# Queries and keys stored in padded parts, v evictions on VectorE, and fewer quantiser levels beside the projections

## The chip, the core and the metric

One of the eight cores of a Trainium2 chip runs the whole kernel. The metric is the device time of one execution in microseconds (us). TensorE is called PE, VectorE DVE, ScalarE ACT, GpSimd POOL, and SyncE SP; "SPq" in a trace row is SyncE's queue of DMA issues.

## The reference

The input x has 4 sequences of 512 tokens with 512 features, all in float32. The layer computes

```
q, k, v = x @ wq.T + bq, x @ wk.T + bk, x @ wv.T + bv     # 32 heads of 16
scores  = einsum("bshd,bstd->bsht", q, k) / 4             # per token: heads against heads, 32 x 32
context = einsum("bsht,bstd->bshd", softmax(scores), v)
x1      = layernorm(x + context)
dq(w)   = NF4 code nearest to w / absmax of its block of 64, times absmax
h       = silu(x1 @ dq(w1).T) * (x1 @ dq(w2).T)           # 1376 hidden features
out     = layernorm(x1 + h @ dq(w3).T)
```

So attention mixes the 32 heads of one token, not tokens, and the three feed-forward weights are quantised and dequantised on the chip.

## The kernel before

The order of work on every engine is written out by hand; engines meet in semaphores alone. There are three stages.

**Projections** (16.6 to 170 us). x is cut into 4 blocks of 512 tokens. For each block PE computes 12 tiles of 128 features x 512 tokens, four each of queries, keys and values (`project`, L1007), counted by `tau` from 0 to 47. Float32 products are made of three matmuls on a high and a low half (`three`, L949), 12 matmuls a tile, into three PSUM banks in turn. The bias is added as ACT evicts a tile, to one of five `qk_p` slots (`queries_keys`, L818) or four `v_t` slots (`values`, L827). SP then stores the tile to DRAM (L599, L604). A slot is free for ACT once its store has landed, and a bank is free for PE once the tile three before is evicted (`psum_free`, L413). The tiles of the next x block are transposed on PE at the 8th to 11th tile of a block; ACT makes the high half (`high`, L789), DVE the low half (`low`, L1194), and PE waits for both at the next block's first tile.

**Attention** (170 to 340 us). Tokens are taken in 8 half blocks of 256 (`hb`), each in 4 groups of 64 tokens (`G` from 0 to 31). A half block needs its queries and keys with the 16 head dimensions on partitions, token by token; that rearrangement is made by the loads, eight DMAs each for queries and keys (`load_side`, L429), of 16 partitions x 32 heads x 32 tokens, so in pieces of 128 B. `q_st` and `k_st` rows are 36 elements apart for 32 tokens (`KS`, L59). A group is then 64 small matmuls on PE (`scores`, L1024), maximum and subtraction on DVE, exponential on ACT, a transposition on DVE, `values` on PE, an eviction on ACT, `back` on PE and `context` on ACT. After eight groups a block's context is added to x on DVE (`add_context`, L1226), with the moments of the layernorm two groups later (`moments`, L1242); ACT normalises (`norm_1`, L856), and PE, ACT and DVE turn the result over for the next stage.

**Feed forward** (from 340 us), bound by the matmuls of `gate_up` and `down`.

The quantiser runs through all stages. 19 units of weights pass 15 levels each; a level is one activation on ACT (`steep`, L785, three `nf_y` buffers) and one minimum-maximum on DVE (`lift`, L1188 and L1184). How many levels stand at which point is written in lists: `LV_P` for each `tau`, `LV_A` for each `G`, `LV_T` and `LV_F` after. DVE runs three further small steps for the next unit at levels 6 to 8 of a unit. In `LV_P` are 78 levels before, in `LV_A` 39.

SP's queue takes the stores in the order of `tau`, with the loads for half blocks 0 and 1 between those of the last block (L609), and in attention, at group 3 of a half block, the queries of the one after the next, and at groups 0 and 1 the keys of the next (L638 to L643). PE waits for both at the first group of a half block (L1027, L1028).

## Time and profile before

Three runs took 755.57, 755.37 and 754.63 us, median 755.37. The profiled execution took 755.57 us, of which the profile's span is 753.8 us.

| engine | busy us | share of the span | instructions |
|---|---|---|---|
| PE | 680.4 | 90% | 5818 |
| DVE | 590.4 | 78% | 810 |
| ACT | 475.8 | 63% | 652 |
| POOL | 108.7 | 14% | 98 |

The 16 DMA engines moved 92.90 MB in 132,850 packets, 90,256 of them under 512 B. The share of DMA is the time that packets took over that of 16 engines. A row of the timeline gives the start and the time of an instruction (of several where it ends in x and a number), what it writes and reads, and in brackets how long its engine stood idle before it and which instruction ended that. PE counts as busy while its pipelined matmuls overlap, so the distance between starts tells its pace.

### The profile page before, as it was taken

How to read it: one execution, taken by the hardware profiler on the slowest of the kernel's cores; microseconds unless marked ns; L12 is line 12 of the kernel's file. 1: busy time of each engine (PE TensorE's matmuls, PEld its weight loads, DVE VectorE, ACT ScalarE, POOL GpSimd, SP SyncE). 2: the span in 40 equal slices, each digit the busy share in tenths (PEclk: the TensorE clock that was granted, in tenths of full speed). 3: DMA queues.
4: the chain of work that ended last, by engine and by line, in shares of the span. 5: the costliest groups of instructions: out<-in, count | busy, mean ns of one | idle time of the engine just before them, and what ended most of it. 6: DMA issues, size and time to landing. Idle time of an engine off the chain costs nothing.

```text
span 753.8 us, 14539 instructions
## 1 busy us (share of the span) xinstructions
PE 680.4 (90%) x5818; PEld 556.7 (74%) x5818; DVE 590.4 (78%) x810; ACT 475.8 (63%) x652; POOL 108.7 (14%) x98
## 2 busy tenths in 40 slices
PE   4969999998986968758999999999999999999983
PEld 3858878787875857647888788888887888888761
DVE  2458999899997997967978998998778885544386
ACT  2559989886845647458638788886657673342134
POOL 0105411231101010101101121111110201000022
PEclk9989999999997988968999999999999999999995
DMA  9934237765684686728023542013313101330447
GB/s 213 231 113 155 98 125 190 175 175 132 108 126 79 178 145 160 198 83 311 1 113 140 194 116 85 17 56 103 140 33 130 63 1 30 138 117 13 158 121 167
DMA packets 132850, 92.90 MB, mean 123 GB/s; under 512 B 90256, under 2 KB 111760, under 8 KB 131504
## 3 DMA queue, kind: packets, MB, share of 16 engines
q1 hardware_dynamic: 131648, 89.88, 43.3%
q10 hardware_dynamic: 1136, 2.10, 1.2%
q8 instruction: 46, 0.75, 0.4%
q14 instruction: 20, 0.16, 0.1%
HBM read 58.07 MB, written 33.88 MB: 122 GB/s over the span
## 4 chain that ended last, share of the span: by engine, by line
PE 54%; DVE 24%; issue 9%; DMA 5%; ACT 5%; POOL 1%; SPq 0%; DVEq 0%; POOLq 0%; ACTq 0%
DVE nf_acc L1188 12%; PE ps_s L950 8%; PE ps_s L952 8%; PE ps_s L951 8%; PE ps_p L950 7%; PE ps_p L952 7%; PE ps_p L951 7%; DMA queries_keys<-qk_p 2%; PE ps_s L1033 2%; ACT nf_y L785 2%; DVE prob L1217 2%; DVE smax L1213 2%; DMA wst<-in_L_attn_wk 2%; PE ps_p L1059 1%; DVE y_tmp L1236 1%
## 5 line engine op out<-in xcount | busy, mean ns | idle before, releaser
L1188 DVE SCALAR_TENSOR_TENSOR nf_acc<-nf_y,nf_acc 128x1024 f32<-128x1024 f32 (+4 forms) x266 | 316.7, 1191 | 35.5 <-ACT nf_y L785 23.6
L785 ACT ACTIVATE nf_y<-nf_w,bound_b 128x1024 f32<-128x1024 f32 (+4 forms) x285 | 286.6, 1048 | 3.7 <-DVE nf_acc L1188 3.3
L705 POOL TENSOR_TENSOR nf_w<-nf_w,nf_rec 128x1024 f32<-128x1024 f32 (+4 forms) x19 | 44.4, 2336 | 308.5 <-DVE nf_rec L1172 308.5
L1322 DVE TENSOR_TENSOR silu<-silu,ps_s 128x512 f32<-128x512 f32 (+1 forms) x44 | 30.1, 685 | 74.5 <-PE ps_s L952 74.4
L950 PE MATMUL ps_p<-x_hl,w_hl 128*128 128x512 f32 x192 | 78.1, 407 | 8.9 <-DVE w_hl L1206 6.3
L950 PE MATMUL ps_s<-x_hl,f_ha 128*128 128x512 f32 x192 | 75.0, 391 | 1.6 <-DVE f_la L1206 1.6
L952 PE MATMUL ps_p<-x_hl,w_hl 128*128 128x512 f32 x192 | 76.3, 397 | 0.0
L951 PE MATMUL ps_p<-x_hl,w_hl 128*128 128x512 f32 x192 | 76.2, 397 | 0.0
L932 ACT ACTIVATE hid_hl<-silu 128x512 fp32r<-128x512 f32 (+1 forms) x44 | 27.8, 632 | 76.1 <-DVE silu L1322 76.1
L952 PE MATMUL ps_s<-x_hl,f_la 128*128 128x512 f32 x192 | 74.8, 390 | 0.0
L951 PE MATMUL ps_s<-x_hl,f_ha 128*128 128x512 f32 x192 | 74.8, 390 | 0.0
L925 ACT ACTIVATE silu<-ps_s 128x512 f32<-128x512 f32 (+1 forms) x44 | 26.2, 597 | 72.1 <-PE ps_s L952 71.9
L1033 PE MATMUL ps_s<-k_st,q_st 32*32 32x64 f32 x2048 | 66.2, 291 | 2.4 <-issue 2.4
L712 POOL TENSOR_TENSOR nf_acc<-nf_acc,nf_max 128x1024 f32<-128x1024 f32 (+4 forms) x19 | 37.1, 1955 | 211.3 <-DVE nf_acc L1188 211.3
L1033 PEld LDWEIGHTS ps_s<-k_st,q_st 32*32 32x32 f32 x2048 | 58.1, 136 | 8.8 <-issue 8.6
L950 PE MATMUL ps_s<-x_hl,f_hb 128*128 128x512 f32 (+1 forms) x160 | 62.4, 390 | 0.0
L952 PE MATMUL ps_s<-x_hl,f_lb 128*128 128x512 f32 (+1 forms) x160 | 62.4, 390 | 0.0
L951 PE MATMUL ps_s<-x_hl,f_hb 128*128 128x512 f32 (+1 forms) x160 | 62.4, 390 | 0.0
L837 ACT ACTIVATE prob<-prob 128x512 f32<-128x512 f32 x32 | 20.2, 630 | 62.6 <-DVE prob L1217 62.6
L950 PEld LDWEIGHTS ps_p<-x_hl,w_hl 128*128 128x128 f32 x192 | 36.6, 191 | 17.7 <-issue 7.0
L1050 PE MATMUL ps_p<-v_bd,probT 128*32 128x68 f32 x1024 | 37.9, 302 | 8.6 <-DVE probT L1223 4.9
L950 PEld LDWEIGHTS ps_s<-x_hl,f_ha 128*128 128x128 f32 x192 | 36.1, 188 | 9.8 <-issue 2.4
(108 smaller groups left out, 1187.4 us busy)
## 6 DMA issues: line engine op xcount, KB each, us to landing
x_hl<-x_parts SPq DMA_DIRECT2D x10, 2048.0 KB, 8.3
queries_keys<-qk_p SPq DMA_DIRECT2D x32, 256.0 KB, 3.4
x_parts<-x_st SPq DMA_DIRECT2D x16, 512.0 KB, 3.6
nf_w<-in_L_ffn_w SPq DMA_DIRECT2D x24, 256.0 KB, 3.1
dequantised<-nf_acc SPq DMA_DIRECT2D x10, 512.0 KB, 2.7
v_blocks<-v_t SPq DMA_DIRECT2D x16, 256.0 KB, 3.2
k_st<-queries_keys SPq DMA_DIRECT2D x64, 64.0 KB, 3.8
v_bd<-v_blocks SPq DMA_DIRECT2D x32, 128.0 KB, 3.5
```

The lines of the kernel that those rows point to most:

```text
L705: pool.tensor_tensor(v, v, nf_rec[0:p, 0:w // QBLOCK].unsqueeze(2).to_broadcast([p, w // QBLOCK, QBLOCK]), ALU.mult).then_inc(s_nnorm, 1)
L712: pool.tensor_tensor(acc, acc, nf_max[0:p, u % 2, 0:w // QBLOCK].unsqueeze(2).to_broadcast([p, w // QBLOCK, QBLOCK]), ALU.mult).then_inc(s ...
L785: act.activation(nf_y[0:p, at % NY, 0:w], nf_w[0:p, u % 2, 0:w], ACT.Identity, bias=bound_b[0:p, i:i + 1], scale=STEEP).then_inc(s_ny, 1)
L925: act.activation(silu[0:rows, s % 2], ps_s[0:rows, 0], ACT.Silu).then_inc(s_silu, 1)
L932: act.activation(hid_hl[0:rows, s % 2, 0], silu[0:rows, s % 2], ACT.Copy).then_inc(s_hh, 1)
L950: pe.matmul(dst, wh, rh, start=start, stop=False)
L951: pe.matmul(dst, wh, rl, start=False, stop=False)
L952: return pe.matmul(dst, wl, rh, start=False, stop=stop)
L1033: t = pe.matmul(ps_s[32 * q:32 * q + 32, G % 2, J2 * H * i:J2 * H * (i + 1)], q_st[hb % 2][rows, :, n], k_st[hb % 2][rows, :, :, n].rearra ...
L1050: t = pe.matmul(ps_p[32 * j:32 * j + 32, G % 2, a * MV:(a + 1) * MV], probT[:, G % 2, i], v_bd[hb % 2][:, :, token], start=True, stop=True)
L1188: dve.scalar_tensor_tensor(out=acc, in0=y, scalar=float(NF4[i + 1]), in1=acc, op0=ALU.min, op1=ALU.max).then_inc(s_nacc, 1)
L1322: dve.tensor_tensor(h, h, ps_s[0:rows, 1], ALU.mult).then_inc(s_hid, 1)
```

## The change

Five things change.

1. The tensor for queries and keys in DRAM gets the order of the attention stage, with 36 elements a head of which 4 are padding. ACT evicts a tile into rows of 36, and the store takes it apart: 16 pieces of 144 B a partition. GpSimd clears the padding of `qk_p` once, first of all.
2. The loads then read whole rows: the queries of a half block are one DMA of 128 rows, the keys still eight DMAs, of 16 rows of 4608 B.
3. Two of the eight key loads go to the place of the query load, the other six stay in two groups, three each.
4. The v tiles are evicted by DVE (`value`) rather than by ACT (`values`, L827), before the levels of the same `tau`.
5. `LV_P` has two levels less in each of the last three blocks (72 in all), `LV_A` has one more at groups 10, 14, 18, 22, 26 and 30 (45 in all).

```diff
-    qk_d = nc.dram_tensor("queries_keys", [2, NBK, E, BK], F32, kind="Internal").ap()
+    qk_d = nc.dram_tensor("queries_keys", [2, NHB, Q4, J2, D, H, KS], F32, kind="Internal").ap()
-    LV_P = [0, 0, 0, 1, 2, 2, 2, 1, 2, 2, 2, 2] + [2, 2, 2, 2, 2, 1, 2, 2, 2, 2, 1, 2] * (NBK - 1)
+    LV_P = [0, 0, 0, 1, 2, 2, 2, 1, 2, 2, 2, 2] + [2, 2, 1, 2, 2, 1, 2, 2, 1, 2, 1, 2] * (NBK - 1)
-        LV_A[8 * b + 10:8 * b + 15] = [1, 1, 1, 1, 1]
+        LV_A[8 * b + 11:8 * b + 14] = [1, 1, 1]
-        qk_p = sb("qk_p", [P, NQK, BK], F32, proj)
+        qk_p = sb("qk_p", [P, NQK, 2 * Q4 * J2, KS], F32, proj)
...
-        def load_side(eng, i, hb, a):
-
-            (q, j), (b, e) = divmod(a, J2), divmod(hb, 2)
-            rows, t0 = slice(32 * q + D * j, 32 * q + D * j + D), TB * e + TI * q + TN * j
-            home = q_st[hb % 2][rows, :, 0:TN] if i == 0 else k_st[hb % 2][rows, j, :, 0:TN]
-            eng.dma_start(home, qk_d[i, b].rearrange("(d h) t -> d h t", h=H)[:, :, t0:t0 + TN]
-                          ).then_inc((s_ldq, s_ldk)[i][hb % 2], 16)
-
-        def load_queries(eng, hb, which=range(Q4 * J2)):
-            for a in which:
-                load_side(eng, 0, hb, a)
+        def load_queries(eng, hb):
+            eng.dma_start(q_st[hb % 2].rearrange("p h n -> p (h n)"),
+                          qk_d[0, hb].rearrange("q j d h n -> (q j d) (h n)")).then_inc(s_ldq[hb % 2], 16)
 
         def load_keys(eng, hb, which=range(Q4 * J2)):
             for a in which:
-                load_side(eng, 1, hb, a)
+                q, j = divmod(a, J2)
+                eng.dma_start(k_st[hb % 2][32 * q + D * j:32 * q + D * j + D, j].rearrange("d h n -> d (h n)"),
+                              qk_d[1, hb, q, j].rearrange("d h n -> d (h n)")).then_inc(s_ldk[hb % 2], 16)
...
+            sp.wait_ge(s_pad, 1)
...
-                    sp.dma_start(qk_d[i, b, P * m:P * m + P], qk_p[:, n % NQK]).then_inc(s_stq[n % NQK], 16)
+                    sp.dma_start(qk_d[i, 2 * b:2 * b + 2, :, :, Q4 * m:Q4 * m + Q4].rearrange(
+                        "e q j r h n -> (r h) (e q j) n"), qk_p[:, n % NQK]).then_inc(s_stq[n % NQK], 16)
...
                     load_queries(sp, hb + 2)
+                    load_keys(sp, hb + 2, range(0, 2))
                 if g < 2 and 0 < hb < NHB - 1:
-                    load_keys(sp, hb + 1, range(4 * g, 4 * g + 4))
+                    load_keys(sp, hb + 1, range(2 + 3 * g, 5 + 3 * g))
...
+            pool.memset(qk_p[:, :, :, TN:], 0.0).then_inc(s_pad, 1)
...
-                act.activation(qk_p[:, n % NQK], ps_p[:, tau % 3], ACT.Identity, bias=bias[:, i, m:m + 1]
-                               ).then_inc(s_qh, 1)
-
-            def values(n):
-                b, m = divmod(n, KC)
-                tau = 3 * KC * b + 2 * KC + m
-                act.wait_ge(s_proj, tau + 1)
-                wait(act, s_stv[n % NV], 16 * (n // NV))
-                act.activation(v_t[:, n % NV], ps_p[:, tau % 3], ACT.Identity, bias=bias[:, 2, m:m + 1]
-                               ).then_inc(s_vev, 1)
+                act.activation(qk_p[:, n % NQK, :, 0:TN], ps_p[:, tau % 3].rearrange("p (a n) -> p a n", n=TN),
+                               ACT.Identity, bias=bias[:, i, m:m + 1]).then_inc(s_qh, 1)
...
-                else:
-                    values(KC * b + m)
...
-                    pe.wait_ge(s_ldq[hb % 2], 16 * Q4 * J2 * (hb // 2 + 1))
+                    pe.wait_ge(s_ldq[hb % 2], 16 * (hb // 2 + 1))
...
+            def value(n):
+                b, m = divmod(n, KC)
+                tau = 3 * KC * b + 2 * KC + m
+                dve.wait_ge(s_proj, tau + 1)
+                wait(dve, s_stv[n % NV], 16 * (n // NV))
+                dve.tensor_scalar(v_t[:, n % NV], ps_p[:, tau % 3], bias[:, 2, m:m + 1], None, ALU.add
+                                  ).then_inc(s_vev, 1)
...
+            dve.wait_ge(s_bias, 16 * 3 * Q4)
             for tau in range(3 * KC * NBK):
+                b, k = divmod(tau, 3 * KC)
+                i, m = divmod(k, KC)
                 for key in P_TURNS.get(tau, []):
                     low(key)
+                if i == 2:
+                    value(KC * b + m)
                 lift(LV_P[tau])
```

## Rows read from the trace of the kernel before

**Rows 1.** Stretches: length, busy of PE, PEld, DVE, ACT, POOL; PEclk, DMA share, GB/s.
```profile
67.00:103.00 36.00, 34.69 (x160) 28.30 (x159) 33.71 (x31) 32.78 (x39) 15.93 (x13) 1.00 0.44 154
250.00:280.00 30.00, 26.21 (x676) 21.99 (x672) 29.05 (x52) 13.80 (x22) 2.92 (x2) 0.90 0.76 155
430.00:500.00 70.00, 70.00 (x326) 57.66 (x325) 64.54 (x69) 59.59 (x74) 12.57 (x5) 1.00 0.28 89
```

**Rows 2.** Timeline of ACT in the projections: start, us, instruction, idle before.
```profile
117.51 0.69 ACT L824 ACTIVATE qk_p<-ps_p,bias 128x512 f32<-128x512 f32 x1
...
120.30 0.69 ACT L824 ACTIVATE qk_p<-ps_p,bias 128x512 f32<-128x512 f32 x1 [1.06 <-PE ps_p L952]
```

**Rows 3.** Timeline of PE at the ends of blocks 1 and 2.
```profile
98.05 0.39 PE L952 MATMUL ps_p<-x_hl,w_hl 128*128 128x512 f32 x1
98.28 0.39 PE L950 MATMUL ps_p<-x_hl,w_hl 128*128 128x512 f32 x1
...
100.43 0.47 PE L950 MATMUL ps_p<-x_hl,w_hl 128*128 128x512 f32 x1 [1.31 <-DVE x_hl L1206]
...
137.03 0.47 PE L950 MATMUL ps_p<-x_hl,w_hl 128*128 128x512 f32 x1 [1.02 <-DVE x_hl L1206]
```

**Rows 4.** Timeline of the start: PE, SyncE's queue, ACT.
```profile
8.28 1.09 PE L964 MATMUL ps_t<-ident,wst 128*128 128x128 f32 x4 [8.28 <-DMA wst<-in_L_attn_wq]
...
21.55 26.35 SPq L599 DMA_DIRECT2D queries_keys<-qk_p  x8
...
40.10 0.69 ACT L824 ACTIVATE qk_p<-ps_p,bias 128x512 f32<-128x512 f32 x1 [4.23 <-DMA queries_keys<-qk_p]
...
49.43 0.77 PE L950 MATMUL ps_p<-x_hl,w_hl 128*128 128x512 f32 x1 [6.26 <-DVE w_hl L1206]
```

**Rows 5.** Timeline at the first group of half block 3.
```profile
208.25 6.58 SPq L434 DMA_DIRECT2D k_st<-queries_keys  x8
...
217.67 2.07 PE L1033 MATMUL ps_s<-k_st,q_st 32*32 32x64 f32 x64 [2.38 <-issue]
...
219.80 0.69 DVE L1213 TENSOR_REDUCE smax<-ps_s 128x16 f32<-128x512 f32 x1 [1.33 <-PE ps_s L1033]
```

**Rows 6.** Timeline of DVE in attention: its longer idle times.
```profile
240.75 1.23 DVE L1188 SCALAR_TENSOR_TENSOR nf_acc<-nf_y,nf_acc 128x1024 f32<-128x1024 f32 x1 [1.76 <-ACT nf_y L785]
...
258.08 0.69 DVE L1213 TENSOR_REDUCE smax<-ps_s 128x16 f32<-128x512 f32 x1 [0.54 <-PE ps_s L1033]
...
329.81 1.29 DVE L1188 SCALAR_TENSOR_TENSOR nf_acc<-nf_y,nf_acc 128x1088 f32<-128x1088 f32 x1 [1.82 <-ACT nf_y L785]
```

**Rows 7.** Stretches with one DMA kind each: query loads, q/k store, v store.
```profile
182.00:184.00 2.00, 2.00 (x61) 1.80 (x63) 2.00 (x2) 0.82 (x1) 0.00 (x0) 1.00 0.63 98
104.50:106.50 2.00, 2.00 (x10) 1.64 (x9) 1.82 (x4) 1.97 (x3) 0.00 (x0) 1.00 0.34 131
63.00:64.50 1.50, 1.50 (x8) 1.17 (x7) 1.50 (x3) 1.46 (x3) 0.00 (x0) 1.00 0.50 175
```

**Rows 8.** Tiles `qk_p` and `k_st`: issues, clearing, key landing (ns min/median/max; landing us).
```profile
L599 SPq DMA_DIRECT2D queries_keys<-qk_p x32: 319/430/2377, 21.6 to 163.3; - x32
...
L434 SPq DMA_DIRECT2D k_st<-queries_keys x64: 538/628/2160, 119.4 to 298.9; - x64
L750 POOL MEMSET k_st<- x2: 2028/2035/2042, 85.0 to 86.9; 128x2304 f32 x2
...
DMA to landing us min/median/max: 2.9/3.8/4.8
```

**Rows 9.** Levels by shape: projections' DVE and ACT, attention's DVE; opening level; one subtraction.
```profile
L1188 DVE SCALAR_TENSOR_TENSOR nf_acc<-nf_y,nf_acc 128x1024 f32<-128x1024 f32 x56 | 76.9, 1374 | 16.2 <-ACT nf_y L785 13.2
L785 ACT ACTIVATE nf_y<-nf_w,bound_b 128x1024 f32<-128x1024 f32 x60 | 66.2, 1145 | 1.7 <-DVE nf_acc L1188 1.7
L1188 DVE SCALAR_TENSOR_TENSOR nf_acc<-nf_y,nf_acc 128x1088 f32<-128x1088 f32 x24 | 31.0, 1291 | 4.2 <-ACT nf_y L785 3.6
272.88 0.71 DVE L1184 TENSOR_SCALAR nf_acc<-nf_y 128x1088 f32<-128x1088 f32 x1
99.60 0.68 DVE L1206 TENSOR_TENSOR x_hl<-ps_s,x_hl 128x512 fp32r<-128x512 f32 x1
```

More of the change, by code:

```diff
@@ L323, in layer_kernel @@
         s_kzero = sem("s_kzero")
+        s_pad = sem("s_pad")
         s_x = [sem(f"s_xin{b}") for b in range(NBK)]
```

## The prediction

> **What bounds the kernel now.** I read the stretches of the timeline first [rows 1]. From 430 us on TensorE never rests (70.00 of 70.00 us) and nothing that the change touches runs there, except that it starts when the stages before it end. So the question is by how much the projection stage (16.6 to 170 us) and the attention stage (170 to 340 us) move their ends.
>
> In the projection stage three engines are nearly full at once: in 67 to 103 us, one block of twelve projections, PE has 34.69 of 36, VectorE (DVE) 33.71 and ScalarE (ACT) 32.78 [rows 1]. Which of them decides is told by the waits. Undisturbed, the evictions of ACT stand 2.80 us apart and ACT waits 1.06 us for the matmuls ahead of one of them: the pace is that of PE [rows 2]. PE itself waits three times for more than a moment [rows 3]: 2.3 us in two waits for the low half of x (`x_hl`), 1.31 us before 100.43 and 1.02 before 137.03, at the block ends, because DVE subtracts late, and 6.3 us once for `w_hl`, near 43 us. That last one begins in the DMA queues: the first store of queries and keys is issued at 21.55 us and lands only near 40 us, behind the loads of x. ACT has five `qk_p` slots, so its sixth eviction stands 4.23 us until that landing; it then runs its queue in order, DVE gets its operands late, and PE resumes at 49.43 us [rows 4].
>
> In the attention stage DVE decides. In 250 to 280 us it is busy 29.05 of 30 us while PE has 26.21 [rows 1]. Its idle time stands in few places, and they are what the change can use: 1.33 us at 218.5 us, where it waits for scores that PE began 2.38 us late [rows 5]; 0.54 us at 257.5 us; and about 1.8 us once in each of three blocks, while ACT normalises the block and has not yet made the next `nf_y` [rows 6]. The 2.38 us of PE are marked "issue", since no compute engine released them. The step there is the first score group of a new half block, which needs the eight key loads; SyncE's queue issues these from 208.25 to 214.83 us, and with the 3.8 us to landing of such a load that ends when PE starts, 217.67 us. This happens at one boundary of the seven, the other load bursts end ahead of the scores.
>
> **The store and load of queries and keys.** Number of small packets first. Before, 64 + 64 loads of 512 packets of 128 B (65,536), and 32 stores of 128 packets of 2 KB. After, 32 stores of 128 x 16 = 2,048 packets of 144 B (65,536), and 8 + 64 loads in rows of 4.6 KB (2,048 in all). The small packets are not removed, they change sides: out of the loads of the attention stage, into the stores of the projection stage. What does a store of 144 B packets take? No row shows one. A packet's time is share x 16 engines x size / rate. The row of key and query loads gives 0.63 x 16 x 128 / 98 = 13.2 ns for 128 B; the one of v stores 0.50 x 16 x 1024 / 175 = 46.8 ns for 1 KB; that of q/k stores 0.34 x 16 x 2048 / 131 = 85 ns for 2 KB [rows 7]. A line through the two stores gives 8.6 ns + 37.3 ns per KB, 14 ns for 144 B, and at 128 B it meets the row of the loads, so I take 14 ns: 128 packets on each DMA engine are 1.8 us a store, against 128 x 85 / 16 = 0.68 us now. Bounds: from below the 13.2 ns of the 128 B loads (1.7 us), from above the 46.8 ns of the 1 KB stores (6.0 us a store). Between ends so far apart I go by the line, since it meets the row nearest in size.
>
> Against supply: of the 36 us of a block the packets now take 0.44, 15.8 us [rows 1], of which 8 x 0.68 = 5.4 us are these stores; with 14 ns it becomes 10.4 + 8 x 1.8 = 24.8 us, and it fits, also against the 2.80 us between two evictions. In the start, where it can't hide, the sixth eviction waits for the first store to drain behind the loads: 1.8 - 0.68 = **+1.1 us** on PE's resumption (+1.0 to +5.3 at the bounds; the following evictions need a store per 3 us, which 1.8 us keeps). The issue on SyncE's queue grows too: 430 ns for a 128-packet store, 628 ns for a 512-packet load [rows 8], so 0.5 ns a packet and near 1.4 us for 2,048; 8 a block are 11 us of a queue that saves four bursts of 8 loads in this stage. Behind a store in that queue stand the loads of `nf_w` and the stores of v and of dequantised weights; they have a unit of 15 levels of lead. The row of 128 B loads shows no penalty over the line [rows 7], but it is of reads from HBM. The Trainium skill, "DMA: Bandwidth & Descriptors", section Specifications, says that below 512 B the DMA engines work by read-modify-write and miss their full rate; by that rule the small writes could cost twice the line's 14 ns, 3.6 us a store, and the sum would be that of rival C instead of A.
>
> The loads: eight key loads of 16 rows and one query load per half block. The 2.38 us wait at 215 us goes; two key loads move to the slot of the queries (after the same wait on the last scores of that buffer), the other six stay in the two slots after. What is late next at 215.29 us is DVE, see below. The new clearing of the pads on GpSimd (320 elements a partition; 2304 take 2.04 us [rows 8], so some 0.3 us) stands ahead of the identity, which PE wants at 8.28 us when its first weights land [rows 4]; it is hidden by that, and would cost 0.3 us bare.
>
> **Evictions of v on DVE, fewer levels beside the projections.** 16 x 0.69 us [rows 2] leave ACT and come to DVE. Six levels leave the stage, at 1.37 us on DVE (mean in this stage) and 1.15 on ACT each [rows 9]. No row has an eviction on DVE; its subtraction on a 128x512 tile takes 0.68 us [rows 9], and I take the 0.69 of ACT (at 1.2, the price of a level of twice the width, four a block would cost 2.0 us more and eat the gain below; nothing near it is quicker). Per block DVE exchanges 2 x 1.37 = 2.7 us for 4 x 0.69 = 2.8: even. ACT gets 2.8 + 2.3 = 5 us of air. That ends the lag with which it makes the high half of x, and DVE the low: the subtraction now follows v's eviction of the tenth projection and two levels, 0.7 + 2.7 + 0.7 = 4.1 us after that projection's end, and PE needs it two projections and a transposition of x later, some 6 us. So the two waits for `x_hl` go: **-2.3 us** (0 to -3.5: the pace of 2.80 us is PE's own, and no more than some tenths of lag in the first third of a block are left to win). The danger is that a v eviction holds DVE until PE has finished, with the levels queued behind it; PE's three banks leave 5.6 us before that returns to it.
>
> **Six more levels beside attention.** They are of the 1088-wide unit: five at 1.29 us and one opening level at 0.71 [rows 9], 7.2 us of DVE where DVE decides. Three stand at the group in which the moments were just taken, where DVE idles for ACT's next level, 1.76 us in the first block and 1.82 in the third [rows 6]; ACT makes the additional `nf_y` ahead, since before that exponential it waits for DVE. They are free: -3.6. The other three stand four groups earlier. In block 0 the 1.33 us at the missing keys absorb one, which is what the quicker load buys; in block 1 the 0.54 us take a part; in block 2 nothing. 7.2 - 3.6 - 1.3 - 0.5 = **+1.8 us** (bounds: -1 if PE's 2.38 us come through in full and more of the levels hide; +7.2 if nothing hides).
>
> **The sum.** -2.3 + 1.1 + 1.8 = +0.6 us. Against the profiled execution's own time, 755.57 us (span 753.8), 756.2; the median of the runs shown is 755.37, 0.2 below that run, so 756.0 there. What a measurement can tell from no change is 0.2%, 1.5 us: no change.
>
> **Rivals.**
> A, my forecast, is the sum, 753.9 to 756.9 us: 0.34.
> B: faster. PE loses more to the late engines than its waits name. The pace is 2.80 us [rows 2], while twelve matmuls at the 0.227 us between two starts near 98 us [rows 3] would be 2.72; if ACT's air gives that back in half of the 34 remaining projections, it is 1.4 us, with 0.7 of lag; and if all of the 2.38 us arrive, the attention costs 0.6. -2.3 - 2.1 + 1.1 + 0.6 = -2.7: 752.7 us. Against it: with ACT idle the 2.80 remain. 0.32.
> C: slower, the small writes. From (36 - 10.4) / 8 = 3.2 us a store (25 ns a packet) on, the DMA engines, not PE, set the pace of the projection stage. At twice the line's price, 28 ns, as if the memory handled each such write two times, a block takes 10.4 + 8 x 3.6 = 39.2 us of them instead of 36: +3.2 in each of four blocks, +2.9 in the start and +1.8 in attention are 755.4 + 17.5 = 773 us. At the upper bound, 6.0 us a store, it would be 58.4 us a block and some 850 us in all. For it: no row has such a write, the smallest store packet here is 1 KB. Against it: the line, and the room up to 25 ns. 0.18, of which 0.03 lie near the upper bound.
> D: slower, the levels. DVE's idle time shrinks anyway and the additional levels hide only by half: 7.2 x 0.5 = 3.6, with -1 for the projections and +1.1: 759 us. For it: DVE has 29 of 30 us. 0.15.
> A further case, that the change doesn't do what it says, would be a load burst that still ends behind the scores; with 72 loads in long rows I give it 0.01, and 757 us.
>
> **Range and chances.** B reaches to 750; C begins at 760 and goes on beyond 773. 750 to 771 leaves out about 0.05 below and 0.12 above. Faster by over 0.2%: B and a little of A's edge, 0.34. Same: 0.32. Slower: C, D, the rest, 0.34.
>
> **What would show it.** Right if: the stores of `qk_p` take some 1.8 us of DMA each and land 2 to 5 us after issue; PE resumes from its early stop near 50.5 us; PE has no wait for `x_hl` at the block ends and starts the scores 2 us earlier relative to the projection; at the first group of half block 3 PE doesn't wait; DVE is idle under 1 us after the moments; attention is about 2 us longer. Wrong if ACT waits for `qk_p` slots beyond the first (C), if DVE's waits for PE vanish in all of attention while its end moves by over 3 us (D), or if the projections run at 2.72 us apart (B).

## The result, and the profile after

The changed kernel takes 766.14 us, median of four runs (764.36 to 769.76). Against the runs of the kernel before on the same chip (median 755.12) that is a ratio of 1.0152, 95% interval 1.0115 to 1.019: 11 us slower. The forecast was 756.0 us, no change, with 750 to 771 as its range; the measured time lies inside the range and on the side that rival C stood for. The profiled execution took 765.74 us, span 763.9, against 755.57 and 753.8 before.

From the timeline of both kernels I took two marks: the first score matmul (end of the projection stage) and the first matmul of the feed-forward stage. They divide the 10.1 us between the spans:

| stage | before | after | difference | forecast |
|---|---|---|---|---|
| projections, to the first scores | 169.85 | 176.68 | +6.8 | -1.2 |
| attention | 179.55 | 182.43 | +2.9 | +1.8 |
| feed-forward and the rest | 404.4 | 404.8 | +0.4 | 0 |

The page of the kernel after: busy time and share of each engine, the largest DMA queue (packets, MB, share of 16 engines), and the chain of work that ended last, by engine.

```profile
PE 682.9 (89%) x5818; PEld 557.0 (73%) x5818; DVE 597.1 (78%) x826; ACT 467.5 (61%) x636; POOL 108.7 (14%) x99
q1 hardware_dynamic: 128704, 91.97, 55.7%
PE 57%; DVE 22%; issue 7%; DMA 7%; ACT 4%; SPq 1%; POOL 1%; POOLq 0%; DVEq 0%; ACTq 0%
```

The queue's packets are about as many as before (128,704 against 131,648) but fill 55.7% of the DMA engines' time instead of 43.3%. The same packets have moved to a side on which they cost more.

The stretches of [rows 1] after the change (length; busy time of PE, PEld, DVE, ACT and POOL; granted clock; DMA share; GB/s):

```profile
67.00:103.00 36.00, 36.00 (x167) 29.66 (x167) 34.41 (x34) 30.07 (x34) 15.68 (x13) 1.00 1.19 121
140.00:170.00 30.00, 27.19 (x119) 21.87 (x118) 21.54 (x19) 19.00 (x21) 4.34 (x2) 1.00 1.07 192
250.00:280.00 30.00, 28.24 (x708) 23.92 (x706) 27.42 (x42) 16.86 (x26) 2.95 (x1) 0.93 0.52 145
```

In the second block PE is now full, 36.00 of 36 us: there the compute side did what was forecast. But the DMA share went from 0.44 to 1.19 while the rate fell from 154 to 121 GB/s (a share over 1: packets of an engine overlap, so from here on a store's price is read from how long stores take to drain, not from the share). In the last block PE, DVE and ACT all have holes. The timeline of ACT and PE of the kernel after shows which (start, length, line, tiles, and in brackets the idle time and what ended it):

```profile
44.27 0.69 ACT L823 ACTIVATE qk_p<-ps_p,bias 128x512 f32<-128x512 f32 x1 [8.35 <-DMA queries_keys<-qk_p]
54.19 0.76 PE L939 MATMUL ps_p<-x_hl,w_hl 128*128 128x512 f32 x1 [10.98 <-DVE w_hl L1195]
...
156.51 0.69 ACT L823 ACTIVATE qk_p<-ps_p,bias 128x512 f32<-128x512 f32 x1 [1.02 <-DMA queries_keys<-qk_p]
163.10 0.69 ACT L823 ACTIVATE qk_p<-ps_p,bias 128x512 f32<-128x512 f32 x1 [4.81 <-DMA queries_keys<-qk_p]
168.50 0.69 ACT L823 ACTIVATE qk_p<-ps_p,bias 128x512 f32<-128x512 f32 x1 [2.53 <-DMA queries_keys<-qk_p]
169.24 0.50 PE L939 MATMUL ps_p<-x_hl,w_hl 128*128 128x512 f32 x1 [2.39 <-ACT qk_p L823]
...
189.43 0.38 PE L1022 MATMUL ps_s<-k_st,q_st 32*32 32x64 f32 x2 [1.73 <-issue]
```

The first two answer to [rows 4]: the sixth eviction stood 8.35 us for a slot instead of 4.23, and PE resumed at 54.19 instead of 49.43. The next ones are new: three waits for slots in the last block, 8.4 us in all, of which the prediction had none. The waits for `x_hl` at the block ends [rows 3] are gone. The chain of waits of the kernel after puts two long pieces on the stores (start, length, what); the second ends just where the last slot comes free:

```profile
25.14 22.79 DMA queries_keys<-qk_p
...
158.80 9.62 DMA queries_keys<-qk_p
```

The row of its DMA issues for the stores (KB each, median us to landing), and groups of its instructions by tile (min/median/max ns, first and last start):

```profile
queries_keys<-qk_p SPq DMA_DIRECT2D x32, 288.0 KB, 11.2
```

```profile
L595 SPq DMA_DIRECT2D queries_keys<-qk_p x32: 409/2352/14922, 22.4 to 175.8; - x32
L1202 DVE TENSOR_SCALAR v_t<-ps_p,bias x16: 651/742/750, 59.6 to 178.5; 128x512 f32<-128x512 f32 x16
L688 POOL MEMSET qk_p<- x1: 365/365/365, 0.7 to 0.7; 128x320 f32 x1
```

A store lands 11.2 us after its issue where the forecast had 2 to 5, and takes 2.35 us of SyncE's queue in the median, not 1.4. These three lines of what to look for (landing, resumption at 50.5, slot waits beyond the first) name C from the trace alone. What they don't tell is whether C is the cause of all 11 us, why the packets are dear, and what the two other edits did.

### The profile page after: what moved, and what is told of

Its sections match the earlier page's. It is cut to its first block, busy times and chain, and to the rows that moved or that the text cites. A ratio compares the mean times of both kernels' runs of the same rounds, so it can differ in the third digit from the quotient of the medians.

```text
span 763.9 us, 14486 instructions
## 1 busy us (share of the span) xinstructions
PE 682.9 (89%) x5818; PEld 557.0 (73%) x5818; DVE 597.1 (78%) x826; ACT 467.5 (61%) x636; POOL 108.7 (14%) x99
## 3 DMA queue, kind: packets, MB, share of 16 engines
q1 hardware_dynamic: 128704, 91.97, 55.7%
## 4 chain that ended last, share of the span: by engine, by line
PE 57%; DVE 22%; issue 7%; DMA 7%; ACT 4%; SPq 1%; POOL 1%; POOLq 0%; DVEq 0%; ACTq 0%
DVE nf_acc L1177 10%; PE ps_p L939 8%; PE ps_s L939 8%; PE ps_s L941 8%; PE ps_p L940 8%; PE ps_s L940 8%; PE ps_p L941 8%; DMA queries_keys<-qk_p 4%; PE ps_s L1022 2%; DVE smax L1210 2%; DVE prob L1214 2%; DMA wst<-in_L_attn_wk 2%; ACT nf_y L784 1%; DVE y_tmp L1233 1%; ACT part L851 1%
## 5 line engine op out<-in xcount | busy, mean ns | idle before, releaser
L823 ACT ACTIVATE qk_p<-ps_p,bias 128x512 f32<-128x512 f32 x32 | 22.0, 688 | 36.2 <-PE ps_p L941 18.6
L1048 PE MATMUL ps_p<-ident,ctmp 128*68 128x128 f32 x128 | 24.1, 327 | 21.6 <-ACT ctx L843 21.1
## 6 DMA issues: line engine op xcount, KB each, us to landing
queries_keys<-qk_p SPq DMA_DIRECT2D x32, 288.0 KB, 11.2
```

What stands on the lines that cost most here:

```text
L1048: t = pe.transpose(ps_p[0:MV, 2 + G % 2, P * a:P * a + P], ctmp[:, G % NCT, a * MV:(a + 1) * MV], ident[:])
```

## Experiments

All kernels were compared with runs of the kernel before on the same chip. Stage times come from the one profiled execution of each kernel, and executions of one kernel lie up to 6 us apart (`aligned` 753.30 to 759.11, `after_late_x` 760.85 to 767.01). So a stage that ends a few us sooner or later says little by itself; a wait that the timeline names says more.

### The parts one by one

My theory at that point: the 144-byte stores cost about 3.5 us each and make most of the loss. The rivals: the levels moved into attention (D), and v on DVE.

`old_layout` is the changed kernel with the old store, old loads and old slots; v on DVE and the new lists of levels stay:

```diff
-    qk_d = nc.dram_tensor("queries_keys", [2, NHB, Q4, J2, D, H, KS], F32, kind="Internal").ap()
+    qk_d = nc.dram_tensor("queries_keys", [2, NBK, E, BK], F32, kind="Internal").ap()
...
+                    sp.dma_start(qk_d[i, b, P * m:P * m + P], qk_p[:, n % NQK]).then_inc(s_stq[n % NQK], 16)
```

> The changed kernel with the store and the loads of queries and keys as before (2 KB store packets, 128 B load packets, key loads four and four); v evictions on DVE and the new lists of levels stay. Theory S (the small store packets cost the 11 us): these go, 753 to 757 us, the sixth eviction waits 4.2 us again, not 8.4, and no later eviction waits for a slot. Theory D (DVE, by its v evictions and the six levels in attention, costs them): 762 us or more.

Measured: 759.36 us, 1.0064 [1.004, 1.0087]. Projections end at 166.3 (-3.6 against before), but attention takes 186.8 us (+7.3).

`layout_only` is the kernel before with the new store, slots, loads and pads, and nothing else:

```diff
+                    sp.dma_start(qk_d[i, 2 * b:2 * b + 2, :, :, Q4 * m:Q4 * m + Q4].rearrange(
+                        "e q j r h n -> (r h) (e q j) n"), qk_p[:, n % NQK]).then_inc(s_stq[n % NQK], 16)
...
-                    load_keys(sp, hb + 1, range(4 * g, 4 * g + 4))
+                    load_keys(sp, hb + 1, range(2 + 3 * g, 5 + 3 * g))
```

> The kernel before with the new layout of queries and keys alone: 144 B stores, long loads, key loads two, three and three. Theory S: 763 to 767 us, all of the loss or a little less, with the DMA share above 1 from the start of the stores to the end of the projections. Theory D: within 2 us of 755.

Measured: 758.92 us, 1.0056 [1.0037, 1.0076]; projections to 173.1 (+3.3), attention 179.0 us (-0.55). The 2.38 us wait for keys of [rows 5] is gone, but attention got only 0.55 us of it.

`values_only` moves the evictions of v to DVE and leaves everything else:

```diff
-                else:
-                    values(KC * b + m)
...
+                if i == 2:
+                    value(KC * b + m)
```

> The kernel before with the v evictions on DVE alone. Theory S: 752 to 755.5 us, since ACT gets air, the waits for x_hl at the block ends (2.3 us) go, and DVE carries 2.8 us more a block. Theory D: DVE late at the block ends, 758 us or more.

Measured: 763.50 us, 1.0121 [1.009, 1.0152]; projections to 171.8 (+2.0), attention 186.2 us (+6.6). DVE is late at the end of the projections, and PE pays in the first scores. From the timeline of `values_only`, GpSimd's work, the opening level on DVE, and the score matmul that waits:

```profile
168.23 2.02 POOL L713 TENSOR_TENSOR nf_acc<-nf_acc,nf_max 128x1088 f32<-128x1088 f32 x1 [6.81 <-DVE nf_acc L1179]
168.73 6.10 DVE L1175 TENSOR_SCALAR nf_acc<-nf_y 128x1088 f32<-128x1088 f32 x1
170.18 4.07 POOL L733 MEMSET v_bd<- 128x1156 f32 x4
...
180.79 0.45 PE L1024 MATMUL ps_s<-k_st,q_st 32*32 32x64 f32 x8 [5.04 <-DVE prob L1216]
```

The 6.10 us follow GpSimd. Over the traces of all twelve kernels, an opening level that starts while GpSimd is at work ends 0.54 to 0.58 us after that work does (35 of 35, of the units 1024 and 1088 wide); one that starts outside it takes 0.67 to 0.73 us (145 of 145). Here GpSimd finishes a unit and at once clears `v_bd`, 6 us without a gap. So some 5 of the 8 us of this run are a meeting of one level with GpSimd, and not the price of evicting v on DVE.

`levels_only` has the new lists alone:

```diff
-    LV_P = [...] + [2, 2, 2, 2, 2, 1, 2, 2, 2, 2, 1, 2] * (NBK - 1)
+    LV_P = [...] + [2, 2, 1, 2, 2, 1, 2, 2, 1, 2, 1, 2] * (NBK - 1)
...
-        LV_A[8 * b + 10:8 * b + 15] = [1, 1, 1, 1, 1]
+        LV_A[8 * b + 11:8 * b + 14] = [1, 1, 1]
```

> The kernel before with the new lists of levels alone (six levels from the projections to attention). By my sum: up to -2.3 in the projections, +1.8 to +3 in attention with the 2.4 us key wait still there, so 755 to 757 us. Theory D: 758 us or more.

Measured: 761.27 us, 1.0079 [1.0049, 1.0109]; projections to 167.0 (-2.9), attention 185.6 us (+6.1), feed-forward +3.2. From its timeline, a wait for keys in attention; a burst of query loads and two waits of ACT for stores of `x_st` that stand behind it; and a wait for a reload of weights in the feed-forward stage, where the kernel before waits 0.3 us:

```profile
197.68 2.07 PE L1033 MATMUL ps_s<-k_st,q_st 32*32 32x64 f32 x64 [2.95 <-issue]
...
283.40 6.31 SPq L434 DMA_DIRECT2D q_st<-queries_keys  x8
293.49 0.60 ACT L811 ACTIVATE x_st<-ps_t 128x512 fp32r<-128x512 f32 x1 [2.06 <-DMA x_parts<-x_st]
296.56 0.60 ACT L811 ACTIVATE x_st<-ps_t 128x512 fp32r<-128x512 f32 x1 [2.47 <-DMA x_parts<-x_st]
...
581.86 0.63 PE L994 MATMUL ps_t<-ident,f_la 128*128 128x128 f32 x4 [2.81 <-DMA f_la<-dequantised]
```

In the kernel before, SyncE issues these query loads at 279.57 us, and ACT waits for no store of `x_st`. With the moved levels they are issued later and the stores of `x_st` stand behind them; DVE's maxima of groups 24 and 25 then start 9.2 us apart instead of 5.6. `old_layout` has 9.1 us at the same place. `layout_only`, `layout_levels_14`, `aligned` and the changed kernel, all with the new loads, have 5.6.

No theory came through whole. Theory S missed in all four: `old_layout` lies 2.4 us above its range, `layout_only` 4.1 below, `values_only` 8.0 above, `levels_only` 4.3 above the sum's. Theory D has the last two and misses the first two.

What follows from the four: the layout costs 3.4 us by itself, v and levels together 3.9, all three 11.0. The effects don't add, and by stage it shows where. In the projections the layout costs 3.3 us and v with the levels win 3.6, but all three together cost 6.8. In attention v with the levels cost 7.3 us under the old layout, 3.6 of them at the stores of `x_st`; all three together cost 2.9. So the small store isn't the whole loss, and the loss that comes only when the parts meet lies in the projections, 7 us there. The exchange of v against levels holds as a pair only: v alone costs 8 us, levels alone 6, both 3.9; but each of the three has a meeting of 3.5 to 5 us in it that isn't the time of the work moved.

### What a store of 144-byte pieces costs

`write_sizes` leaves out the whole layer: it moves constants by DMA, six stores (in the last case six loads) at a time, and waits until each six have drained. One case:

```diff
+            case(1, lambda n: sp.dma_start(parts[n].rearrange("a p n -> p a n"), t36[:]))
```

> Only DMAs, no layer: seven ways to store 256 KB (288 KB where padded) six times back to back, one way to load it, each case ended before the next. Theory L (line of the sum: 8.6 ns + 37 ns per KB and packet): 144 B packets take 1.8 us a store, the 128 B ones 1.7, 256 B at 1.1, 512 B at 0.9, 2 KB at 0.7; the load of 128 B pieces like their store. Theory R (each write under 512 B handled twice): 3.6, 3.4, 2.3 us and 0.9 for 512 B, the load of 128 B stays at 1.7. Theory U (it is the unaligned start that costs): the 144 B pieces 36 apart and the 128 B pieces 36 apart are slow, the 128 B pieces 32 apart and the 144 B pieces 64 apart (starts at multiples of 256 B) are at 1.7 to 1.8.

The stretches of `write_sizes`, one a case, in this order: pieces of 2,048 B; 144 B lying 144 B apart (the changed kernel's form); 128 B, 128 apart; 128 B, 144 apart; 144 B, 256 apart; 256 B, 256 apart; 512 B, 512 apart; load of 128 B pieces (length, POOL, clock, DMA share, GB/s):

```profile
2.50:7.00 4.50, 0.00 (x0) 1.00 0.94 350
8.00:29.25 21.25, 0.00 (x0) 1.00 1.39 83
31.00:40.00 9.00, 0.00 (x0) 1.00 1.48 175
41.50:62.50 21.00, 0.00 (x0) 1.00 1.32 75
64.75:81.75 17.00, 0.00 (x0) 1.00 1.24 104
84.25:91.75 7.50, 0.00 (x0) 1.00 0.94 210
92.75:98.75 6.00, 0.00 (x0) 1.00 0.91 262
99.75:109.00 9.25, 0.00 (x0) 1.00 1.07 170
```

Each stretch holds six transfers. 144 B pieces take 21.25 / 6 = 3.54 us a store, 27.7 ns for each of 128 packets on a DMA engine: twice the 14 ns of my line, as rival C had it (28 ns). But size isn't the reason. 128 B pieces that lie 128 apart take 1.50 us a store, 11.7 ns a packet, *less* than the line; the same pieces 144 apart take 3.50. So where a piece begins in DRAM decides; in SBUF these pieces lie 128 B apart in both cases. At 256 B apart, 144 B pieces still take 2.83, though each begins at a multiple of 256: so how it ends seems to decide as well. (In SBUF they begin at multiples of 144 B, and no run has such pieces with whole beginnings on both sides.) Theory R is out, since 128 B pieces can be cheap, and theory U had this last case at 1.7 to 1.8. The Trainium skill, "DMA: Bandwidth & Descriptors", section Specifications, has the DMA engines work by read-modify-write below 512 B; these runs agree that the rate falls with size (350 GB/s at 2,048 B, 175 at 128), but show a doubling only for pieces that are ragged, and none for whole ones of 128 or 256 B (1.50 and 1.25 us). Here the measurement decides.

`write_units`, later, asks for the unit in which a piece has to be whole. It leaves out the whole layer as well:

> Only DMAs again: eight stores of strided pieces, six times each. If a write costs more where it doesn't fill whole 64 B pieces: 144 B and 160 B pieces 192 apart, 160 B 160 apart and 128 B 160 apart at 3.3 us a store or more, 192 B pieces 192 apart at about 2 us. If 32 B pieces decide: 160 B pieces at either distance and 128 B ones 160 apart are as quick as the 192 B ones, only the 144 B are slow. For 256, 512 and 2048 B pieces with a gap of 16 B: slower than the 1.4, 1.1 and 0.9 us of the aligned ones by the same 2 us of 2048 packets' share, so 2.4, 1.6 and 1.0.

The stretches of `write_units`, six stores each, in this order: 144 B pieces 192 apart; 128 by 160; 160 by 160; 160 by 192; 192 by 192; 256 by 272; 512 by 528; 2,048 by 2,064:

```profile
2.75:20.25 17.50, 0.00 (x0) 1.00 1.35 101
22.00:34.25 12.25, 0.00 (x0) 1.00 1.42 128
36.00:48.50 12.50, 0.00 (x0) 1.00 1.34 157
50.25:62.75 12.50, 0.00 (x0) 1.00 1.35 157
64.50:77.00 12.50, 0.00 (x0) 1.00 1.36 189
78.50:88.50 10.00, 0.00 (x0) 1.00 1.17 157
90.50:96.50 6.00, 0.00 (x0) 1.00 0.99 262
98.75:103.00 4.25, 0.00 (x0) 1.00 0.98 370
```

Of the 16 x 128 pieces here, all that are whole in units of 32 B, start and length, cost 2.04 to 2.08 us a store, whether or not they are whole in 64 B too: 160 by 160 and 192 by 192 take the same 12.50 us. (128 B pieces on multiples of 128, in `write_sizes`, were cheaper still, 1.50 against 2.04 on multiples of 32.) 144 B has half a unit and costs 2.92 even 192 apart. The penalty ends with size: 256 B pieces 272 apart pay 1.67 instead of 1.25 (2.4 expected), from 512 B on there is none (6.00 against 6.00). That would fit a memory written in 32 B units where a part of a unit costs an extra access; no run shows it. The Trainium skill, "Collectives: The Full Stack", section Rules for kernel authors, asks for buffers aligned to 32 bytes so that hardware read-modify-write is avoided; that is said of collectives, and the numbers above agree for plain stores.

### Is that price the cause? Pieces of whole units

`aligned` is the changed kernel with heads 32 elements apart instead of 36, in the slots, in HBM and in `q_st` and `k_st`: pieces of 128 B at multiples of 128, as many as before, with no pads. v on DVE and the new lists stay:

```diff
-    qk_d = nc.dram_tensor("queries_keys", [2, NHB, Q4, J2, D, H, KS], F32, kind="Internal").ap()
+    qk_d = nc.dram_tensor("queries_keys", [2, NHB, Q4, J2, D, H, TN], F32, kind="Internal").ap()
...
-        qk_p = sb("qk_p", [P, NQK, 2 * Q4 * J2, KS], F32, proj)
+        qk_p = sb("qk_p", [P, NQK, 2 * Q4 * J2, TN], F32, proj)
...
-            pool.memset(qk_p[:, :, :, TN:], 0.0).then_inc(s_pad, 1)
```

> The changed kernel with heads 32 elements apart instead of 36, in DRAM, in the evicted tile and in the attention tiles: the store's pieces are 128 B that start at multiples of 128 B, as many packets as before (65,536), long loads as in the change. Theory U (writes that don't fill whole aligned pieces cost double): a store drains in 1.75 us instead of 3.8, so the DMA share in the projections falls well below 1, no slot wait after the first, the projections end near 167 us, and with attention at 182 to 183 us as in the changed kernel 754 to 757 us. Theory N (the number of small store packets costs it, wherever they start): 763 us or more. If PE reads columns 32 elements apart more slowly than 36, the small matmuls get longer than 290 ns.

Measured: 755.13 us, median of 12 runs, 0.9995 [0.998, 1.0011]. All 11 us are gone by making each packet 16 B shorter, with the number of packets unchanged. (The bytes fall by a ninth, which by `write_sizes` can't make up for 3.50 against 1.50 us.) From the timeline of `aligned`, its stretch of the second block, and its issues of the stores:

```profile
41.39 0.69 ACT L823 ACTIVATE qk_p<-ps_p,bias 128x512 f32<-128x512 f32 x1 [5.59 <-DMA queries_keys<-qk_p]
50.71 0.77 PE L939 MATMUL ps_p<-x_hl,w_hl 128*128 128x512 f32 x1 [7.63 <-DVE w_hl L1195]
```

```profile
67.00:103.00 36.00, 36.00 (x168) 29.58 (x167) 33.68 (x34) 28.71 (x33) 15.25 (x13) 1.00 0.64 144
```

```profile
L596 SPq DMA_DIRECT2D queries_keys<-qk_p x32: 359/466/14517, 21.5 to 160.2; - x32
```

The wait for a slot is 5.59 us, the only one of the stage, PE resumes at 50.71 us (forecast for 1.8 us stores: near 50.5), and the DMA share falls back from 1.19 to 0.64. The projections end at 168.5 (-1.4 against before; forecast -1.2), attention takes 181.3 us (+1.8; forecast +1.8). With a store about as cheap as the prediction assumed (1.50 us against its 1.8), its sum holds for both stages; what is inside the attention term doesn't, see below. A store now takes 0.47 us of SyncE's queue in the median, a fifth of the 2.35 us in the changed kernel, for the same 2,048 packets: the number of packets isn't what made the queue slow. (The profiled execution, 759.11, was the slowest of the twelve: its feed-forward stage has the same 2.8 us wait for a reload as `levels_only`.)

### The early stop, and the supply behind it

The stop near 43 us begins behind the loads of x. `after_late_x` and `before_late_x` issue the loads of the last two blocks (2 and 3 in the code) after the fifth and the ninth store:

```diff
-            for b in range(2, NBK):
-                for e in range(2):
-                    load_x(sp, b, e)
...
+                if tau in (5, 9):
+                    for e in range(2):
+                        load_x(sp, 2 + (tau == 9), e)
```

> The changed kernel with the loads of x for blocks 2 and 3 issued after the fifth and the ninth store instead of ahead of all. Theory Q (the first 4.8 us are lost because the first stores queue behind the loads of x): the sixth eviction waits under 2 us instead of 8.4, PE resumes near 45 instead of 54 us, but the stores of the last block are still short of DMA time: 758 to 763 us. If the small packets alone fill the engines: 766 still.

> The kernel before with the same delay of the x loads. Theory Q: no slot wait at 40 us, PE's 6.3 us stop shrinks to 2 at most, the projections end 4 to 5 us earlier, 749 to 753 us if the later stages keep step. If the stop has another cause (DVE's levels in its queue): 754 to 756 us.

`after_late_x`: 763.17 us, 1.0087 [1.0056, 1.0118]. PE resumes at 46.55 us, 7.6 us sooner, yet in the profiled execution the projections end at 176.6, where they did. (That execution took 767.01 us, the slowest of seven; the median is 3.0 us under the changed kernel's.) From its timeline and its waits (16 to 180 us; us in total, times, longest):

```profile
46.55 0.47 PE L939 MATMUL ps_p<-x_hl,w_hl 128*128 128x512 f32 x1 [3.02 <-DVE w_hl L1195]
```

```profile
ACT qk_p L823 <- DMA queries_keys<-qk_p: 17.1, 9, 4.9
```

The time was paid back in slot waits: 17.1 us in nine instead of 17.5 in six. So what the DMA engines can supply sets the end of the stage, not the early stop; that they are full throughout isn't shown (in the changed kernel their share falls to 0.27 at 72 to 76 us). `before_late_x`: 751.12 us, 0.9924 [0.9899, 0.9949]; projections end at 166.3, 3.5 us sooner, and no eviction waits for a slot. Where stores are cheap, ending the early stop is a gain of 4.6 us on the kernel before; where they are dear, most of the 7.6 us won at the start is lost again.

`aligned_late_x` joins both, the late loads and the aligned pieces:

> The same with the loads of x for blocks 2 and 3 issued after the fifth and the ninth store. Theory U and theory Q together: PE's stop near 43 us shrinks to about 2 us and nothing gives it back later, 749 to 753 us. Theory N: 761 us or more.

Measured: 749.77 us, 0.9927 [0.991, 0.9944]; projections end at 160.5 us, 7.9 us sooner than in `aligned`, with no slot wait; feed-forward starts at 340.96. (This profiled execution was the fastest of its kernel and that of `aligned` the slowest; between the medians lie 5.4 us.)

### The levels in attention

`layout_levels_14` is `layout_only` with three of the six levels moved, those that the prediction called free, at the groups in which the moments were just taken (14, 22, 30):

```diff
-    LV_P = [...] + [2, 2, 2, 2, 2, 1, 2, 2, 2, 2, 1, 2] * (NBK - 1)
+    LV_P = [...] + [2, 2, 1, 2, 2, 1, 2, 2, 2, 2, 1, 2] * (NBK - 1)
...
-        LV_A[8 * b + 10:8 * b + 15] = [1, 1, 1, 1, 1]
+        LV_A[8 * b + 10:8 * b + 14] = [1, 1, 1, 1]
```

> The new layout alone (as in the run before) plus three of the six levels moved, those at the group after the moments, where I called them free. If they are free: attention stays at 179 us and the projections get up to 1.5 us shorter, 756 to 759 us in all. If they cost as the others: 760 to 763 us.

Measured: 768.26 us, 1.0142 [1.0101, 1.0182], 9.3 us over `layout_only`: no theory had that. The loss lies at the beginning. Projections end at 179.2 instead of 173.1, with 19.1 us of slot waits instead of 11.7; then PE waits 4.17 us at 191.03 and 2.85 at 197.07. The first of these two is the meeting of `values_only` again, an opening level that starts while GpSimd is at work and stands 5.43 us:

```profile
182.84 5.43 DVE L1183 TENSOR_SCALAR nf_acc<-nf_y 128x1088 f32<-128x1088 f32 x1
183.62 4.07 POOL L731 MEMSET v_bd<- 128x1156 f32 x4
```

From the first long wait for context on, the timelines of the two kernels run alike. Of `layout_levels_14`:

```profile
254.16 1.04 PE L1058 MATMUL ps_p<-ident,ctmp 128*68 128x128 f32 x4 [3.99 <-ACT ctx L851]
```

and of `layout_only`, with the shorter wait of the second block:

```profile
244.25 1.04 PE L1058 MATMUL ps_p<-ident,ctmp 128*68 128x128 f32 x4 [4.72 <-ACT ctx L851]
...
278.49 1.89 PE L1058 MATMUL ps_p<-ident,ctmp 128*68 128x128 f32 x8 [1.95 <-ACT ctx L851]
```

From there to the feed-forward stage it is 361.69 - 254.16 = 107.53 us with the additional levels and 352.10 - 244.25 = 107.85 without. The two at groups 22 and 30 are free, as forecast; the one at 14 lies before that mark and isn't told apart from the disturbance. Why fewer levels beside the projections made these end 6 us later is open. But the run narrows it: with dear stores the moved levels alone bring this loss, v needn't be on DVE for it, and with cheap stores (`aligned`) more levels moved bring none.

The other three, four groups earlier, are seen in the kernel after. Its timeline of PE and DVE, for [rows 6]:

```profile
240.00 1.63 PE L1048 MATMUL ps_p<-ident,ctmp 128*68 128x128 f32 x8 [2.95 <-ACT ctx L843]
248.18 1.23 DVE L1177 SCALAR_TENSOR_TENSOR nf_acc<-nf_y,nf_acc 128x1024 f32<-128x1024 f32 x1 [0.51 <-ACT nf_y L784]
285.14 1.89 PE L1048 MATMUL ps_p<-ident,ctmp 128*68 128x128 f32 x8 [2.93 <-ACT ctx L843]
293.37 0.73 DVE L1173 TENSOR_SCALAR nf_acc<-nf_y 128x1088 f32<-128x1088 f32 x1 [0.56 <-ACT nf_y L784]
```

DVE's idle time after the moments shrank from about 1.8 us to 0.5, as forecast. PE's wait before the context of a block grew from 1.95 to 2.95 us (3.05 at 330.87), but that isn't the early levels: `layout_levels_14` has none of them and the same wait,

```profile
288.57 1.89 PE L1058 MATMUL ps_p<-ident,ctmp 128*68 128x128 f32 x8 [2.99 <-ACT ctx L851]
```

and gets it back later. The price of the early ones is read from the same mark to the feed-forward stage, which has the levels at 18 and 26 in it: 359.11 - 248.77 = 110.34 us in the kernel after against 107.53 in `layout_levels_14`. That is 1.4 us for each of the two; a level takes 1.29 us of DVE, so none of it is absorbed.

### The best of it

`aligned_layout_late_x` is the kernel before with the aligned layout and the late loads of x, without v on DVE and without the new lists:

> The kernel before with the 32-element layout (128 B store pieces, long loads, key loads two, three and three) and the later loads of x; v evictions on ACT and the old lists of levels. It tells what the levels and the v evictions still bring once the stores are cheap. If they bring nothing (in the runs so far they take 3.5 us from the projections and give 3 us back in attention): 749 to 751 us, as with them. If they are worth their place: 752 us or more. If they only cost: under 749.

Measured: 748.79 us, 0.9908 [0.9885, 0.9931], the fastest version tried and 7 us under the kernel before. Most of this is the later loads of x, which alone gave 751.12 us. Attention takes 177.8 us, 1.7 under the kernel before and 1.5 under `before_late_x` (179.3): that is what the new loads bring where the stores don't disturb. On the whole time, the ratios 0.9908 and 0.9924 have intervals that overlap, so the gain by the layout isn't clear of noise. `aligned_late_x`, which has v on DVE and the levels as well, was 749.77, inside each other's spread: once stores are cheap, those two edits bring nothing that these runs can tell.

## Why the prediction was right or wrong

The range held the time and C's price of a store was there, but the likeliest case was wrong. That the range held is in part luck: C's own figure, 773 us, lies outside it, and only because C was too high did the time fall inside. Point by point:

- **Price of a store packet: the step that failed.** The line through 1 KB and 2 KB stores [rows 7] gave 14 ns and 1.8 us a store; `write_sizes` has 27.7 ns and 3.54 us. I let the row of 128 B *loads* decide between the ends, and loads of that size have no penalty (1.54 us for such a transfer), nor do whole 128 B stores (1.50). The line was about right in size for whole pieces (11.7 ns) and blind to where pieces begin and end. C's number (28 ns, "handled two times") was right; its reason, smallness, wasn't.
- **+1.1 us in the start:** +4.8 at PE's resumption in the changed kernel, +1.3 with cheap stores in `aligned`. The bounds (+1.0 to +5.3) held both. The rule behind the term, one store's longer drain, gives only 3.54 - 0.68 = 2.9 us (C's number); the wait for the slot grew by 4.1.
- **"24.8 of 36 us, it fits":** with 3.54 us a store it is 10.4 + 8 x 3.54 = 38.7 us, over the 36. Against C's own reckoning (+3.2 in each of four blocks) the second and third block showed no slot wait at all; that five slots and the lead carried them is my reading, not shown. The loss came together in the last block, +5.2 us, where loads of queries, keys, values and `nf_w` run beside the stores. So C was too high: 773 us forecast, 766 measured.
- **The waits for `x_hl`, -2.3:** they are gone, and the lag against the kernel before falls from 4.4 us at the end of the first block to 1.65 at the end of the third: -2.75. `old_layout` shows the same without the small stores (projections -3.6). Of the 2.75 the two waits are 2.33, so the pace gained 0.4 us as well, B's mechanism at small size; where the evictions stood 2.80 us apart before, at the start of the third block, they still do (109.16 and 111.96).
- **v on DVE:** 0.74 us each, 0.69 forecast. Even with the levels cut, as forecast. Without (`values_only`) 8 us of loss, some 5 of them the level that stood behind GpSimd, which was in no part of the prediction.
- **Levels in attention, +1.8:** `aligned` has it (+1.8), but by other terms. The later levels are free, as forecast (shown for 22 and 30). The early ones were to be absorbed in part, 1.3 us in block 0 and 0.5 in block 1; the two that can be read cost 1.4 us each, 2.8 together. With all six, attention takes 180.4 us in `aligned_late_x` and 181.3 in `aligned`, 2.6 and 3.5 over `aligned_layout_late_x`. The quick loads bring 1.5 to 1.7, forecast 1.3 of absorption. So the agreement of the total is in part luck. The changed kernel has +2.9, 1.1 more. Its wait of 1.73 us at 189.43, which `aligned` doesn't have, stands before the last two of group 3's 64 score matmuls, where the program waits for no load; the trace says only "issue", and the cause is open.
- **The keys' landing:** 214.83 + 3.8 us is 218.6, a microsecond after PE started; with the shortest landing of [rows 8], 2.9 us, it is 217.7. The reading holds: with the new loads (`layout_only`) that wait is gone.
- **D (half hidden, 759 us):** the early three don't hide, the later ones do; as a cause of the 11 us it fell, since `aligned` keeps every level and loses nothing.
- **Pads:** 365 ns, hidden; forecast 0.3.
- **Issue:** 2.35 us, forecast 1.4 by the number of packets. The rule was wrong too: `aligned` issues as many in 0.47 us, and the shortest issue of the changed kernel is 0.41. In `write_sizes`, too, such an issue takes 3.04 us in the median for the ragged pieces and 1.31 for the whole ones.

What stays open: why moved levels and dear stores together cost the projections 6 us in `layout_levels_14` and 7 in the changed kernel. That cheap stores end it is shown (`aligned`), the order of events isn't.

## What to carry to other kernels

Before moving pieces under 512 B from a load to a store, work out whether each written piece begins and ends on a 32 B boundary: 16 B of padding for the sake of a tile's pitch cost 11 us here, and could be left out at no cost. Don't price a write by the row of a read of the same size; when the ends of a bound are a factor of three apart, the number from which the DMA engines set the pace (here 3.2 us a store) is the thing to hold it against. Where a stage is set by supply, ending one wait gives back most of what it wins; and put stores that free slots ahead of bulk loads that nobody needs yet (4.6 us here). When one edit of several is run alone, look in the trace where its time goes before calling it the edit's price: here 5 and 3.6 us were meetings with GpSimd and with other DMAs.

## What the runs showed of the hardware

- A store of 16 x 128 pieces: 1.50 us at 128 B whole in 128, 2.04 to 2.08 whole in 32 B, 2.83 to 3.54 with a partial unit; none of it from 512 B on. I had expected a rule by size.
- PE read `q_st` and `k_st` with heads 32 elements apart as fast as 36 apart (285 and 290 ns in the median), and ACT wrote into the padded slots in the same 0.69 us as before, so the pads bought nothing here.
- A store of 2,048 packets takes 0.47 us of SyncE's queue in the median when it drains quickly (`aligned`) and 2.35 us when it doesn't (the changed kernel).
- A reload of weights in the feed-forward stage sometimes lands 2.8 us late for PE (2.81 in `levels_only`, 2.83 in `aligned`), where it is 0.3 in the kernel before. What decides it isn't shown; the profiled execution of `aligned` was its slowest.
- DVE's opening level stands while GpSimd works: started during GpSimd's work it ends 0.54 to 0.58 us after it, up to 6.10 us long, against 0.67 to 0.73 otherwise. That one engine holds the other is read from these times; no run moves GpSimd's work to test it.
